# Self-attention: the window mask added on DVE together with the row maximum, instead of by mask products on PE

### What does this kernel compute?

```python
logits = jnp.einsum('bqhmd,bkhd->bhmqk', q, k) * SM_SCALE
mask = (j > i) | (j <= i - SLIDING_WINDOW)              # i query, j key, window 128
logits = jnp.where(mask, -jnp.inf, logits)
m = jnp.max(logits, axis=-1, keepdims=True)
e = jnp.exp(logits - m)
w = e / (jnp.sum(e, axis=-1, keepdims=True) + exp(sinks - m))
out = jnp.einsum('bhmqk,bkhd->bqhmd', w, v)
```

### What does the change do?

The mask stays in SBUF in f32 in a buffer of its own. PE writes the scores alone. DVE, for each span and head, adds the mask and the score, scaled by -1, writes the result into the slot of the probabilities, and delivers its minimum over the row as the negated maximum; four operations in a half-step where there were two. ScalarE takes the exponential of the slot in place, with scale -1. PE may overwrite a score slot when DVE has read it, and DVE now waits for the slot of the probabilities to be free. The two casts to bf16 at the start are gone.

```diff
-        masks = keep.x[:, 0:2, :].rearrange("p t d -> p (t d)")[:, 0:KEYS]
-        masks_bf = sb("masks_bf", [P, KEYS], BF16)
-        ident_bf = sb("ident_bf1", [P, P], BF16)
+        masks = sb("masks", [P, KEYS])
...
-                    pe.wait_ge(exp_done, at(b, N_HALVES, max(h - 1, 0)))
-                    for side in range(HEADS_H):
-                        nc.tensor.matmul(score[:, held, side, 0:KEYS], ident_bf[:, :], masks_bf[:, :], start=True, stop=False)
+                    pe.wait_ge(negm_ready, at(b, N_NEGM, 4 * max(h - 1, 0)))
...
-                                                  kT[r, g, 0:hi - lo], start=False, stop=(q == 1))
+                                                  kT[r, g, 0:hi - lo], start=True, stop=True)
...
                 def maxima(h):
                     dve.wait_ge(score_done, at(b, N_HALVES, h + 1))
+                    if h >= PROB_SLOTS:
+                        dve.wait_ge(probs_turned, at(b, N_HALVES, h - PROB_SLOTS + 1))
...
                     for q, (lo, hi) in enumerate(SPANS):
-                        nc.vector.tensor_reduce(negm[:, g % 3, q, two], score[:, h % 2, :, lo:hi], AX_X, ALU.max, negate=True)\
-                          .then_inc(negm_ready, 1)
+                        for side in range(HEADS_H):
+                            m = h % 2 * HEADS_H + side
+                            nc.vector.tensor_tensor_reduce(
+                                out=probs[:, h % PROB_SLOTS, side, lo:hi], in0=score[:, h % 2, side, lo:hi], in1=masks[:, lo:hi], scale=-1.0,
+                                scalar=-NEG, op0=ALU.add, op1=ALU.min, accum_out=negm[:, g % 3, q, m:m + 1]).then_inc(negm_ready, 1)
...
-            nc.scalar.activation(ident_bf[:, :], keep.ident[:, :], ACT.Copy).then_inc(consts_cast, 1)
-            nc.scalar.activation(masks_bf[:, :], masks, ACT.Copy).then_inc(consts_cast, 1)
...
                 def exponentials(h):
-                    if h >= PROB_SLOTS:
-                        act.wait_ge(probs_turned, at(b, N_HALVES, h - PROB_SLOTS + 1))
...
-                            op = nc.scalar.activation(probs[:, h % PROB_SLOTS, side, lo:hi], score[:, h % 2, side, lo:hi],
-                                                      ACT.Exp, bias=negm[:, g % 3, q, m:m + 1],
+                            op = nc.scalar.activation(probs[:, h % PROB_SLOTS, side, lo:hi], probs[:, h % PROB_SLOTS, side, lo:hi],
+                                                      ACT.Exp, scale=-1.0, bias=negm[:, g % 3, q, m:m + 1],
```

More of the change, by code:

```diff
@@ L95, in self_attention @@
     STEPS = N_HALVES + LAG
+    N_NEGM = 4 * N_HALVES
     FIRST = len(JOBS) - LAG - 1
@@ L155, in self_attention @@
         w_out_in = sem("w_out_in")
-        consts_cast = sem("consts_cast")
         half_power_set = sem("half_power_set")
@@ L207, in _ @@
             sp.dma_start(keep.ident[:, :], dram["ident"]).then_inc(consts_in, 16)
-            sp.dma_start(masks, dram["masks"]).then_inc(late_in, 16)
+            sp.dma_start(masks[:, :], dram["masks"]).then_inc(late_in, 16)
             sp.dma_start(sinks[:, :], broadcast_rows(dram["sinks"])).then_inc(late_in, 16)
@@ L288, in project_out @@
                         pe.wait_ge(w_out_in, 16)
-                        pe.wait_ge(exp_done, at(b, N_HALVES, N_HALVES - 1))
+                        pe.wait_ge(negm_ready, at(b, N_NEGM, N_NEGM - 4))
                     pe.wait_ge(oT_copied, at(b, N_GROUPS, 2 * (pair + 1)))
@@ L310, in _ @@
                         turn_qk(j - 2)
-                    if j == FIRST:
-                        pe.wait_ge(consts_cast, 2)
                     if j >= FIRST:
@@ L355, in maxima @@
                 def maxima(h):
-                    g, two = h // 2, slice(h % 2 * HEADS_H, (h % 2 + 1) * HEADS_H)
+                    g = h // 2
                     dve.wait_ge(score_done, at(b, N_HALVES, h + 1))
-                    for q, (lo, hi) in enumerate(SPANS):
-                        nc.vector.tensor_reduce(negm[:, g % 3, q, two], score[:, h % 2, :, lo:hi], AX_X, ALU.max, negate=True)\
-                          .then_inc(negm_ready, 1)
+                    if h >= PROB_SLOTS:
+                        dve.wait_ge(probs_turned, at(b, N_HALVES, h - PROB_SLOTS + 1))
+                    else:
+                        dve.wait_ge(probs_turned, at(b, N_HALVES, 0))
+                    dve.sem_inc(keep.passed, 1)
+                    for q, (lo, hi) in enumerate(SPANS):
+                        for side in range(HEADS_H):
[3 more added lines that the diff above has]
+                                scalar=-NEG, op0=ALU.add, op1=ALU.min, accum_out=negm[:, g % 3, q, m:m + 1]).then_inc(negm_ready, 1)
                     if h % 2:
-                        dve.wait_ge(negm_ready, at(b, 2 * N_HALVES, 2 * h + 2))
+                        dve.wait_ge(negm_ready, at(b, N_NEGM, 4 * h + 4))
                         nc.vector.tensor_tensor(
@@ L491, in _ @@
             keep.load_for_cross_attention(act, dram)
-            act.wait_ge(consts_in, 16 * N_CONSTS)
-            act.wait_ge(late_in, 16 * 3)
-            nc.scalar.activation(ident_bf[:, :], keep.ident[:, :], ACT.Copy).then_inc(consts_cast, 1)
-            nc.scalar.activation(masks_bf[:, :], masks, ACT.Copy).then_inc(consts_cast, 1)
             with act.Fori(0, B) as b:
@@ L511, in exponentials @@
                     g = h // 2
-                    if h >= PROB_SLOTS:
-                        act.wait_ge(probs_turned, at(b, N_HALVES, h - PROB_SLOTS + 1))
                     if h % 2 == 0 and g >= 3:
                         act.wait_ge(den_ready, at(b, N_GROUPS, g - 2))
-                    act.wait_ge(negm_ready, at(b, 2 * N_HALVES, 2 * h + 2))
+                    act.wait_ge(negm_ready, at(b, N_NEGM, 4 * h + 4))
                     for q, (lo, hi) in enumerate(SPANS):
```

### What does the profiler show before the change?

One profiled execution on the slowest core, in us unless ns is written; L12 is line 12 of the kernel. 1 busy time (PEld: TensorE's weight loads), 2 busy tenths in 40 slices (PEclk: granted clock), 3 DMA queues, 4 the chain that ended last, 5 costly groups with the idle time before them and its releaser, 6 DMA issues.

```text
span 1295.7 us, 24647 instructions
## 1 busy us (share of the span) xinstructions
PE 1173.1 (91%) x7948; PEld 746.0 (58%) x7948; DVE 921.4 (71%) x1820; ACT 644.8 (50%) x1541; POOL 444.1 (34%) x586
## 2 busy tenths in 40 slices
PE   5989989999977889986998979989899999999997
PEld 2554555564556634564445644466344788888885
DVE  4856848839737878586785768677786777777776
ACT  1641632722724756683666836676576333333331
POOL 3745636627624600251003500044000243443343
PEclk9999999999997989998999989999899999999999
DMA  8000000000100010001000010000101333333311
GB/s 334 10 9 1 8 8 0 16 0 0 46 0 1 2 52 2 1 2 53 2 1 2 1 54 2 2 2 1 39 2 44 119 117 109 114 113 113 114 56 47
DMA packets 24372, 51.81 MB, mean 40 GB/s; under 512 B 4168, under 2 KB 8202, under 8 KB 24140
## 3 DMA queue, kind: packets, MB, share of 16 engines
q1 hardware_dynamic: 21788, 40.72, 9.8%
q10 hardware_dynamic: 2480, 9.77, 1.9%
HBM read 49.16 MB, written 1.32 MB: 39 GB/s over the span
## 4 chain that ended last, share of the span: by engine, by line
PE 51%; issue 8%; DVE 5%; ACT 3%; POOL 2%; DVEq 0%; ACTq 0%; POOLq 0%
PE outs L1497 8%; PE xscore L1477 8%; PE wide L755 7%; PE wide L1444 6%; PE wide L781 4%; PE outs L755 3%; PE xturn L755 3%; PE xscore L781 3%; PE wide L1344 3%; PE wide L1375 2%; ACT probs L2076 2%; PE xscore L1344 1%; DVE mx_part L1772 1%; DVE qTx L1797 1%; ACT kTx L2025 1%
## 5 line engine op out<-in xcount | busy, mean ns | idle before, releaser
L2076 ACT ACTIVATE probs<-xscore 128x512 f32<-128x512 f32 (+1 forms) x416 | 225.1, 593 | 118.9 <-PE xscore L1477 116.7
L1772 DVE TENSOR_REDUCE mx_part<-wide 128x1 f32<-128x448 f32 x352 | 197.9, 616 | 22.7 <-PE wide L1444 21.8
L1022 POOL TENSOR_TENSOR act_w<-prod,mix_w 128x512 f32<-128x512 f32 x66 | 107.0, 1622 | 183.5 <-DVE prod L926 177.9
L1477 PE MATMUL xscore<-qTx,kTx 128*128 128x256 bf16 (+1 forms) x832 | 137.6, 283 | 23.7 <-DVE qTx L1797 13.7
L1497 PE MATMUL outs<-probs,v 128*32 128x256 f32 (+2 forms) x1792 | 144.2, 396 | 0.1
L520 ACT ACTIVATE probs<-score,negm 128x128 f32<-128x128 f32 (+1 forms) x256 | 104.1, 418 | 59.2 <-DVE negm L359 59.2
L1477 PEld LDWEIGHTS xscore<-qTx,kTx 128*128 128x128 bf16 (+1 forms) x832 | 64.1, 100 | 120.3 <-ACT probs L2076 79.5
L472 POOL TENSOR_TENSOR probs<-probs,rden 128x256 f32<-128x256 f32 (+1 forms) x128 | 103.6, 839 | 58.7 <-DVE rden L375 58.7
L1444 PE MATMUL wide<-kTx,qT 128*128 128x448 bf16 (+1 forms) x448 | 108.4, 343 | 2.3 <-ACT v L2066 1.9
L305 PE MATMUL proj<-shared,xT 128*128 128x512 f32 x192 | 95.5, 626 | 11.0 <-DMA b_qkv<-in_qkv_b 9.3
L454 POOL TENSOR_TENSOR y_sin<-hT,sin 128x256 f32<-128x256 f32 x80 | 90.7, 1156 | 40.8 <-DVE hT L400 40.8
(11 more groups left out here) (196 smaller groups left out, 2283.9 us busy)
## 6 DMA issues: line engine op xcount, KB each, us to landing
mix_w<-mix_rows SPq DMA_DIRECT2D x66, 256.0 KB, 3.3
weights<-in_pairs SPq DMA_DIRECT2D x33, 384.0 KB, 3.1
ctxT<-in_ctxT SPq DMA_DIRECT2D x3, 1601.0 KB, 6.9
shared<-in_qkv_wT ACTq DMA_DIRECT2D x3, 1024.0 KB, 10.0
w_out<-in_out_wT ACTq DMA_DIRECT2D x1, 2048.0 KB, 19.3
ctxT<-in_ctxT ACTq DMA_DIRECT2D x1, 1601.0 KB, 20.7
b_qkv<-in_qkv_b ACTq DMA_DIRECT2D x3, 512.0 KB, 11.0
xT<-in_xT SPq DMA_DIRECT2D x4, 256.0 KB, 2.7
```

What stands on the lines that cost most here:

```text
L1022: self.nc.gpsimd.tensor_tensor(self.act_w[:, par, :], self.prod[:, par, :], self.mix[c][:, slot, :], ALU.mult)\
L1477: mm = nc.tensor.matmul(score[pair][0:n, e * T:(e + 1) * T], kT[:, g * GH + j, t * P:t * P + n], qT[:, g % 2, j, :], start=True, stop=True)
L1772: nc.vector.tensor_reduce(mx_part[:, q, e, c - 1:c] if c else mx[:, q, e, 0:1], max_bank(g, i)[:, 0:cols], AX_X, ALU.max).then_inc(mx_read ...
L2076: nc.scalar.activation(probs[0:n, m % 6, :, :].rearrange("p e t -> p (e t)"), score[pair][0:n, :], ACT.Exp).then_inc(exp_done, 1)
```

### How long did it take before?

| | value |
|---|---|
| time, median of 3 runs | 1294.94 us (1294.59 to 1297.86) |
| profiled execution: its time, its span | 1297.55 us, 1295.7 us |
| busy in the span: PE, DVE, ACT, POOL | 1173.1, 921.4, 644.8, 444.1 us |
| granted TensorE clock, mean | 0.98 of full |
| mask products on PE (L254), first 330 us | 108 of 0.326 us, 26.4 us |
| maxima on DVE (L359), whole span | 128 of 0.547 us, 64.9 us |
| exponentials on ACT (L520), whole span | 256 of 0.418 us, 104.1 us |

### Faster or slower?

The edit cost 1.4% of the run time.

The changed kernel took 1314.39 us (median; 1313.78 to 1315.02) against 1296.22 us (1294.59 to 1297.86). The ratio is 1.0138, with an interval of 1.0118 to 1.0157: 18 us slower, 15 to 20 us by the interval. Before, it is 92.7 us from one batch's last output sum to the next's, and the self-attention went on to about 388 us; "some 82 us" and "about 370 us" above are too low.

A forecast was written before the change was run, and what follows sets the result against it. The prediction took DVE to set the pace: 0.42 us more in 14 half-steps of each of four batches, 23.5 us, plus some 2 us for delivering accumulated results, gave a forecast of 1320 us, range 1306 to 1350.

The forecast's parts named there:

- DVE sets the pace and PE's relief is nearly worthless: Self-attention half-steps, pipeline filled: DVE busy nearly all 2.30 us; taking 0.49 us of mask products from PE helps PE alone.
- The way to the other side: DVE maxima: four operations take the same 1.0 us, PE's relief shortens DVE's waits for scores; about 1290 us, 5% chance faster.
- the sum's one term: DVE maxima: four operations take 1.43 us against 1.01, 0.42 us more in 14 half-steps of four batches, 23.5 us.

### Why was the prediction right, and which step of it was not?

The main cause of the 18 us is not the DVE work that was priced, but two side effects. DVE stood still for about 2.6 us each time its loop over batches turned, and PE ran at half clock for some 6 us near the first transposes of probabilities in three batches, and for 3 us before the fourth value products in the first. Writing DVE's loop out took the time from 1314.39 to 1303.14 us; filling 2 us of idle PE per batch with products nobody reads took it to 1307.18 us. With both edits the median was 1301.75 us, and a run that kept its full clock through the self-attention took 1297.03 us.

The account by stages of the self-attention, whose last output sum came 19.1 us later (384.67 to 403.76 us):

| part | how it is worked out | us |
|---|---|---|
| stall of DVE at the loop's turn | last output sum to the end of the next first key sum, 10.2 to 10.4 us against 7.7, three times | +7.8 |
| PE at half clock | the same stages at both levels: 2.35 us in three batches, 1.70 in the first | +8.8 |
| longer DVE and ScalarE work, less PE's relief | 1.31 us in each of four batches at full clock | +5.2 |
| start of the first batch without the casts | what is left of the first batch, which grew by 0.33 us in all | -2.7 |

Up to the first output sum of the cross-attention 2.3 us of it come back. The clock falls there in both kernels (0.83 in the mean of 20 us windows); what gives the time back is open. The span grew by 16.3 us, the medians by 18.2.

Point by point:

- DVE sets the pace and PE's relief is nearly worthless: this held for the kernel before. With the mask products left out of it and nothing put in their place, the time fell by 2.7 us, though 0.49 us x 64 = 31 us of work left PE. It did not hold beside the new DVE operations: with these in place and DVE's loop written out, a batch at full clock took 97.12 us with the products still on PE as mere load and 93.8 without, 3.3 us apart.
- The way to the other side, that the four operations take the same 1.0 us and PE's relief brings about 1290 us: no. They took 1.19 us, and the relief alone brought 1294 us.
- The step that failed is the size of the sum's one term, 0.42 us more DVE work in each of 14 half-steps of a batch, 23.5 us. It added the durations of four operations to 1.43 us. In the timeline a 128-element operation is followed after 0.21 us and a 256-element one after 0.34 us, and the group lasts 1.19 us against 1.01. The net cost at full clock was 1.31 us per batch, 5.2 us in all, and not 23.5 (1.1 us per batch with the loop written out). How much of it is DVE's work depends on what it is set against, since the two edits do not add up: with the 0.83 us per batch that the relief brought before, the longer work is 2.1 us per batch; with the products still on PE it is 97.12 - 92.7 = 4.4 us, 17.7 us in four batches, much nearer to the forecast term. So the sum was too high in DVE's work and had PE's relief too low.
- Nothing was said of the loop and of PE's clock. Together they cost 16.6 us and filled the place of the mis-sized term. Without them the account gives 1296.2 + 5.2 - 2.7 = about 1299 us, outside the range of 1306 to 1350 us and hardly above the kernel before, whose single runs go up to 1299.9 us. That the kernel became slower by the size that was forecast is luck.

On the stall: the changed line added (2204 - 1820) / 4 = 96 DVE instructions to the loop body by the counts of the page. That the stall belongs to the turn is shown by the written-out program, which has the same operations and no stall. That it is a fetch of instructions is strongly supported by the DMA queues. Between 100 and 385 us, which hold all three turns, the kernel before moves no packet of instructions. The changed kernel moves these:

```profile
q14 instruction: 15, 0.12, 0.1%
q8 instruction: 1, 0.02, 0.0%
```

With DVE's program written out, and no other engine's program changed, queue 14 moves 6 in place of 15. One packet falls into each of the three stalls. Around the first, from 109.5 to 113.5 us in slices of 0.1 us, DVE stands still from 110.20 to 112.71 us:

```profile
DMA  0000000000002000000000000000000000000300
q14 instruction: 2, 0.02, 1.6%
```

The first packet comes between 110.7 and 110.8 us, some 0.5 us after DVE's last operation has ended. The profile does not tie DVE's wait to it, and no run varied the length of the body alone. The Trainium skill ("Runtime: NRT & Kernel Launch", section "Instruction fetch mechanics") says that a taken branch whose target is no longer in the fetched pages makes the engine wait for a fetch. The trace agrees: a stall only at the turn, only with the longer body, and an instruction packet in each stall.

On the clock: taking the products from PE also gave it a longer wait at one place of each batch. After the scores that go with the end of the projection PE had 2.07 us to wait for the last copy of queries by ScalarE, where it had waited 0.20 us. With the products left out of the kernel before and DVE's operations untouched, the wait was 1.76 us already; there the clock did not fall. In batches 2 to 4 the granted clock then fell from 1.00 to 0.50; six transposes took 1.54 us instead of 0.88 and the scores 1.65 instead of 0.93, and DVE, which sets the pace, waited for them. With the idle time filled by eight products that nobody reads, the clock stayed at 1.00 and 7.2 us came back. The same idle time in the first batch brought no fall there, and none in the second batch of the kernel with DVE's program written out. So the idle stretch is needed for the fall here, but it is not enough; what decides between the cases is open. The Trainium skill ("TensorE: Matmul & The Clock Gate", Part 1) says that the array's clock has two levels, chosen by how busy it has been of late, and that the same kernel can differ with the phase at its start. The trace agrees: the 2 us windows have 0.50 or 1.00 except where a change falls into one, and equal stretches differ.

In the first batch another fall, ahead of the fourth value products, made twelve of them last 4.49 us instead of 2.80 and cost 1.70 us. A fall at the start of the third batch's projection cost next to nothing: that batch took 99.06 us, the ones beside it 98.89.

One more side effect cost nothing that shows: with the two casts gone, ScalarE loads its function table at each turn of its own loop, four times 1.28 us instead of once. The load of the second batch, at 102.65 us, lies in a wait of ScalarE that lasts until 117.97 us.

### What carries over to other kernels?

Work taken from an engine that is not the pace-setter can cost a part of what it brings: it lengthens that engine's idle stretches, and on PE a stretch of 2 us was followed by about 6 us at half clock in three of four batches. What such work is worth is not fixed either: the mask products cost 0.8 us per batch before the change and 3.3 us after it. When an edit replaces few instructions by many inside a loop, look at the loop's turn in the timeline for a wait put down to issue, and count instructions, and packets of the instruction queues, as well as durations. Price a group of short operations by start to start in a timeline, not by the sum of mean durations.

### What did the runs show of the hardware?

- A DVE operation that delivers a row minimum beside its full output is two instructions in the trace. The second is busy for 80 ns and no delay shows: the next operation starts with it, 0.07 to 0.08 us before the first has ended.
- The turn of DVE's loop cost 2.5 to 2.6 us with 96 more instructions in the body, with one 8 KB packet of instructions in each stall, and nothing before.
- An addition of 128 x 8 elements from SBUF took from 166 to 1071 ns on DVE (the changed kernel with the mask products put back on PE as mere load). In the longest one it ended when GpSimd's division did:

```profile
159.84 3.18 POOL L481 TENSOR_TENSOR probs<-probs,rden 128x256 f32<-128x256 f32 x4 [2.39 <-DVE rden L384]
161.97 1.07 DVE L372 TENSOR_TENSOR sink_arg<-negm,sinks 128x8 f32<-128x8 f32 x1
```

  GpSimd's four end at 163.02, the addition at 163.04. The Trainium skill ("SBUF — State Buffer", section "SBUF: two separate sides") says that a DVE operation with two SBUF inputs and a GpSimd operation that reads SBUF exclude each other, the later one waiting. The trace agrees, and the new operations, with one input in PSUM, kept their 282 and 417 ns beside the same divisions (273 to 421 ns over all 256).
